# Second attention's maxima taken for two query tiles at once, on eight Trainium2 cores

## What was changed

Two row maxima become one. The low half of the array's rows takes query tile 2j from Q1 and the high half tile 2j+1 from a new copy Q2 (rows 64 to 127 of the query's high part), each with 64 rows of keys, into two neighbouring banks; one VectorE maximum reads both. This product leaves out the queries' low part, which the old one had in rows 64 to 127; it is used for the maximum alone, and the scores are made as before. The two banks are one buffer, so a pair waits for the maximum before it. ScalarE makes one more copy for each query, and the high part of every step of heads 0 to 6; VectorE still makes the low part of every eighth step. In the last head VectorE makes high and low parts of every third step. VectorE takes its maximum at step n and not n+1. Normalised tiles are transposed as each is ready, in all passes.

```diff
@@ -156,7 +156,7 @@
         MX1 = sb("MX1", [P, 4, USTEPS])
         MR = sb("MR", [P, TG])
         PH = sb("PH", [P, 8, GT], F16)
-        sb("BEYOND", [P, 952])
+        Q2 = sb("Q2", [P, 4, GT], F16)
         early = ExitStack()
         WST = sb("WST", [P, 4, 3, F0], F32, early)
         RGU = sb("RGU", [P, E1, 2 * I1], F32, early)
@@ -315,15 +315,12 @@
                 nc.vector.tensor_scalar(m.xn[:, i:i + 1, :], X[:, ds(g * TG + i, 1), :], m.mv[:, i, 0:1],
                                         m.rs[:, i:i + 1], ALU.subtract, ALU.mult).then_inc(m.sem["xn"], 1)
 
-        def norm_xn_wait(v, p, g):
-            v.wait_ge(chain(p).sem["xn"], (nf(p, g) + 1) * TG)
-
         def norm_transpose(pe, p, g, bank):
 
-            norm_xn_wait(pe, p, g)
             if nf(p, g):
                 pe.wait_ge(chain(p).sem["xt"], nf(p, g))
             for i in range(TG):
+                pe.wait_ge(chain(p).sem["xn"], nf(p, g) * TG + i + 1)
                 last = nc.tensor.transpose(PS[:, bank, i * P:(i + 1) * P], chain(p).xn[:, i, :], ID32[:, :])
             last.then_inc(chain(p).sem["xp"], 1)
 
@@ -1180,17 +1177,18 @@
 
         EARLY = 2
         early_q = {(28 + u, 1): u for u in range(EARLY)}
-        early_list = [(u, kc * TG + i) for kc in range(NG - 2) for u in range(EARLY) for i in range(TG)]
-        early_list += [(u, (NG - 2) * TG + i) for u in range(EARLY) for i in range(TG)]
-
-
-        early_count = {(35, 0): 2, (35, 1): 2, (36, 0): 2, (36, 1): 2, (38, 1): 4, (39, 1): 4, (40, 1): 3, (41, 1): 3,
-                       (42, 1): 2}
+        MPAIRS = NG * TG // 2
+        early_list = [(u, kc * 2 + j) for kc in range(NG - 2) for u in range(EARLY) for j in range(2)]
+        early_list += [(u, (NG - 2) * 2 + j) for u in range(EARLY) for j in range(2)]
+
+
+        early_count = {(35, 0): 1, (35, 1): 1, (36, 0): 1, (36, 1): 1, (38, 1): 2, (39, 1): 2, (40, 1): 1, (41, 1): 2,
+                       (42, 1): 1}
         early_m, taken = {}, 0
         for at, count in early_count.items():
             early_m[at] = early_list[taken:taken + count]
             taken += count
-        order = early_list + [(u, t) for u in range(HEADS) for t in range(USTEPS) if (u, t) not in early_list]
+        order = early_list + [(u, t) for u in range(HEADS) for t in range(MPAIRS) if (u, t) not in early_list]
         m_index = {at: t for t, at in enumerate(order)}
 
         def unit_step(n):
@@ -1200,8 +1198,10 @@
 
         def maximum_at(n):
 
-            at = unit_step(n + MLEAD)
-            return at if at and at not in early_list else None
+            if n % 2 or unit_step(n + MLEAD) is None:
+                return None
+            u, st = unit_step(n + MLEAD)
+            return None if (u, st // 2) in early_list else (u, st // 2)
 
         def round_at(uu):
 
@@ -1211,12 +1211,29 @@
 
             return uu + 2 if EARLY <= uu + 2 < HEADS else None
 
-        def on_act(st):
-            return st % 8 != 7
-
-        def by_act_of(step):
-
-            return 7 * (step // 8) + min(step % 8 + 1, 7)
+        def kind(step):
+
+            if step >= (HEADS - 1) * USTEPS:
+                return "pool" if step % 3 != 2 else "dve"
+            return "pool" if step % 8 != 7 else "sub"
+
+        def made(step, *kinds):
+
+            return sum(kind(t) in kinds for t in range(step + 1))
+
+        def high_wait(eng, s, step):
+
+            if kind(step) == "dve":
+                eng.wait_ge(s["phv"], made(step, "dve"))
+            else:
+                eng.wait_ge(s["pha"], made(step, "pool", "sub"))
+
+        def split_wait(eng, s, step):
+
+            if kind(step) == "pool":
+                eng.wait_ge(s["plp"], made(step, "pool"))
+            else:
+                eng.wait_ge(s["plv"], made(step, "sub", "dve"))
 
         def att1_ready(eng):
 
@@ -1232,10 +1249,11 @@
 
             a.wait_ge(s["qp"], u + 1)
             nc.scalar.copy(Q1[:, u % 4, :], PS[:, bank, :]).then_inc(s["qhi"], 1)
+            nc.scalar.copy(Q2[64:P, u % 4, :], PS[64:P, bank, :]).then_inc(s["qhi"], 1)
 
         def query_dve(v, s, u, bank):
 
-            v.wait_ge(s["qhi"], u + 1)
+            v.wait_ge(s["qhi"], 2 * u + 2)
             nc.vector.tensor_copy(QB[0:64, u % 4, :], Q1[0:64, u % 4, :])
             nc.vector.tensor_tensor(Q1[64:P, u % 4, :], PS[64:P, bank, :], Q1[64:P, u % 4, :],
                                     ALU.subtract).then_inc(s["qlo"], 1)
@@ -1243,20 +1261,22 @@
         def maximum_pe(pe, s, u, pos):
 
             t = m_index[u, pos]
-            kc, i = divmod(pos, TG)
+            kc, j = divmod(pos, 2)
             if pos == 0:
                 pe.wait_ge(s["qlo"], u + 1)
-            if t >= 2:
-                pe.wait_ge(s["mx"], t - 1)
-            nc.tensor.matmul(PS[:, M_BANK + t % 2, :], Q1[:, u % 4, i * P:(i + 1) * P], KA[:, kc * GT:(kc + 1) * GT],
-                             start=True, stop=True).then_inc(s["sm"], 1)
+            if t:
+                pe.wait_ge(s["mx"], t)
+            for half, q in enumerate((Q1, Q2)):
+                rows, i = slice(64 * half, 64 * half + 64), 2 * j + half
+                last = nc.tensor.matmul(PS[:, M_BANK + half, :], q[rows, u % 4, i * P:(i + 1) * P],
+                                        KA[rows, kc * GT:(kc + 1) * GT], start=True, stop=True)
+            last.then_inc(s["sm"], 1)
 
         def maximum_dve(v, s, u, pos):
 
             t = m_index[u, pos]
-            kc, i = divmod(pos, TG)
             v.wait_ge(s["sm"], t + 1)
-            nc.vector.reduce_max(MX1[:, u % 4, i * NG + kc:i * NG + kc + 1], PS[:, M_BANK + t % 2, :], AX.X)\
+            nc.vector.reduce_max(MX1[:, u % 4, 2 * pos:2 * pos + 2], PS[:, M_BANK:M_BANK + 2, :], AX.X)\
                 .then_inc(s["mx"], 1)
 
         def att1_early_pe(pe, s, r, half):
@@ -1269,8 +1289,8 @@
                 if m_index[u, pos] == 0:
 
                     pe.wait_ge(ffn_s["prod"], FFN_N)
-                if pos % TG == 0:
-                    pe.wait_ge(kv_s["free"], 2 * (pos // TG) + 1)
+                if pos % 2 == 0:
+                    pe.wait_ge(kv_s["free"], 2 * (pos // 2) + 1)
                 maximum_pe(pe, s, u, pos)
 
         def att1_early_act(a, s, r, half):
@@ -1313,8 +1333,8 @@
                         pe.wait_ge(s["mrow"], uu + 1)
                     if n >= 2:
 
-                        if on_act((n - 2) % USTEPS):
-                            pe.wait_ge(s["pha"], by_act_of(n - 2))
+                        if kind(n - 2) != "dve":
+                            pe.wait_ge(s["pha"], made(n - 2, "pool", "sub"))
                         else:
                             pe.wait_ge(s["p32"], n - 1)
                     bank = PS[:, S_BANK + st % 2, :]
@@ -1324,10 +1344,7 @@
                 if unit_step(n - AVLAG):
                     vu, vst = unit_step(n - AVLAG)
                     step = n - AVLAG
-                    if on_act(vst):
-                        pe.wait_ge(s["plp"], by_act_of(step))
-                    else:
-                        pe.wait_ge(s["plv"], step // 8 + 1)
+                    split_wait(pe, s, step)
                     if vst == 0 and vu:
                         pe.wait_ge(s["oev"], vu)
                     w = 2 * D1 + 1
@@ -1377,13 +1394,10 @@
                     a.wait_ge(s["st"], n + 1)
                     if n >= 4:
 
-                        if on_act((n - 4) % USTEPS):
-                            a.wait_ge(s["plp"], by_act_of(n - 4))
-                        else:
-                            a.wait_ge(s["plv"], (n - 4) // 8 + 1)
+                        split_wait(a, s, n - 4)
                     nc.scalar.activation(P32[:, st % 4, :], PS[:, S_BANK + st % 2, :], ACT.Exp,
                                          scale=SCALE1).then_inc(s["p32"], 1)
-                    if on_act(st):
+                    if kind(n) != "dve":
                         if n >= RP:
                             a.wait_ge(s["av"], n - RP + 1)
                         nc.scalar.activation(PH[:, st % RP, :], PS[:, S_BANK + st % 2, :], ACT.Exp,
@@ -1404,8 +1418,8 @@
                                     ALU.add).then_inc(s["xb"], 1)
             for n in range(HEADS * USTEPS):
                 st = n % USTEPS
-                if on_act(st):
-                    pool.wait_ge(s["pha"], by_act_of(n))
+                if kind(n) == "pool":
+                    high_wait(pool, s, n)
                     if n >= RP:
                         pool.wait_ge(s["av"], n - RP + 1)
                     nc.gpsimd.tensor_tensor(PL[:, st % RP, :], P32[:, st % 4, :], PH[:, st % RP, :],
@@ -1421,26 +1435,29 @@
             att1_ready(v)
             for n in range(-2 * USTEPS, (HEADS + 2) * USTEPS):
                 uu, st = divmod(n, USTEPS)
+                if maximum_at(n):
+                    maximum_dve(v, s, *maximum_at(n))
                 split = unit_step(n - SPLIT_LAG)
-                if split and not on_act(split[1]):
```

(14 more changed lines are left out.)

## The computation

```python
def _L1_attn_ref(x, Wq, Wkv, Wo, norm_w, norm_b, out_norm_w, out_norm_b):
    # x: (4, 256, 128) as written, called here with (2, 2048, 128); 8 heads of 64, one shared k and v
    xn = layer_norm(x, norm_w, norm_b)
    q = xn @ Wq
    kv = xn @ Wkv
    k, v = (kv[..., :DIM_HEAD], kv[..., DIM_HEAD:])
    q = q.reshape(b, n, HEADS, DIM_HEAD).transpose(0, 2, 1, 3) * SCALE
    sim = jnp.einsum('bhid,bjd->bhij', q, k) * COS_SCALE
    attn = jax.nn.softmax(sim.astype(jnp.float32), axis=-1).astype(sim.dtype)
    out = jnp.einsum('bhij,bjd->bhid', attn, v)
    out = out.transpose(0, 2, 1, 3).reshape(b, n, INNER)
    out = out @ Wo
    return layer_norm(out, out_norm_w, out_norm_b)

x = x + 0.5 * _L0_ffn_ref(_layernorm(x, axis=-1), ...)
x = x + _L0_attn_ref(_layernorm(x, axis=-1), ...)          # first attention
x = x + 0.5 * _L0_ffn_ref(_layernorm(x, axis=-1), ...)
x = x + 0.5 * _L1_ffn_ref(_layernorm(x, axis=-1), ...)     # mixture of experts
x = x + _L1_attn_ref(_layernorm(x, axis=-1), ...)          # second attention
x = x + 0.5 * _L1_ffn_ref(_layernorm(x, axis=-1), ...)
```

## Baseline

| | us |
|---|---|
| median of 3 runs | 1101.35 |
| the runs | 1101.33, 1101.35, 1112.54 |
| profiled execution, its own time | 1100.5 |
| span of its slowest core | 1098.5 |
| TensorE busy in the span | 954.8 (87%) |
| VectorE busy | 803.0 (73%) |
| ScalarE busy | 681.6 (62%) |
| GpSimd busy | 562.0 (51%) |

### Profiler output for the unedited kernel

One profiled execution on the slowest core, in us unless ns is written; L12 is line 12 of the kernel. 1 busy time (PEld: TensorE's weight loads), 2 busy tenths in 40 slices (PEclk: granted clock), 3 DMA queues, 4 the chain that ended last, 5 costly groups with the idle time before them and its releaser, 6 DMA issues. The chain is left out here.

```text
span 1098.5 us, 17194 instructions; the slowest of 8 cores (1091.2 to 1098.5 us)
## 1 busy us (share of the span) xinstructions
PE 954.8 (87%) x5806; PEld 415.5 (38%) x5806; DVE 803.0 (73%) x1389; ACT 681.6 (62%) x1170; POOL 562.0 (51%) x621
## 2 busy tenths in 40 slices
PE   5989899899899998999999999889967688888846
PEld 2434333333343333333333344343423245555522
DVE  4696678787878788888877555676357859888456
ACT  5856466666666666666666764455545268788923
POOL 4988433433533344334343464554634268787933
PEclk9999999999999999999999999999989779999967
DMA  8400100000000001000000000000000000000000
GB/s 237 131 1 1 30 1 1 9 21 1 1 21 10 1 1 30 1 1 1 1 1 1 1 1 1 1 1 1 1 1 1 0 1 2 1 1 1 2 0 10
DMA packets 20006, 14.57 MB, mean 13 GB/s; under 512 B 5040, under 2 KB 17232, under 8 KB 19920
## 3 DMA queue, kind: packets, MB, share of 16 engines
q1 hardware_dynamic: 19920, 13.48, 4.6%
HBM read 10.06 MB, written 0.26 MB: 9 GB/s over the span
## 5 line engine op out<-in xcount | busy, mean ns | idle before, releaser
L745 POOL TENSOR_TENSOR HL<-H,HH 128x512 f16<-128x512 f32 x256 | 301.0, 1178 | 377.4 <-ACT HH L715 375.0
L1595 DVE TENSOR_REDUCE MX<-PS 128x2 f32<-128x1024 f32 x128 | 155.8, 1217 | 13.6 <-PE PS L1577 13.6
L715 ACT CAST HH<-H 128x512 f16<-128x512 f32 x256 | 156.7, 612 | 14.3 <-DVE H L811 14.1
L708 ACT ACTIVATE SG<-PS 128x512 f32<-128x512 f32 x150 | 89.5, 597 | 110.2 <-PE PS L354 109.6
L1588 ACT ACTIVATE P<-PS 128x1024 f32<-128x1024 f32 x128 | 131.2, 1025 | 40.5 <-PE PS L1571 39.6
L803 DVE SCALAR_TENSOR_TENSOR SG<-SG,PS 128x512 f32<-128x512 f32 x150 | 102.8, 685 | 66.8 <-ACT SG L708 65.3
L1411 POOL TENSOR_TENSOR PL<-P,PH 128x512 f16<-128x512 f32 x112 | 133.5, 1217 | 35.0 <-ACT PH L1389 33.6
L811 DVE SCALAR_TENSOR_TENSOR H<-SG,PS 128x512 f32<-128x512 f32 x106 | 72.5, 684 | 94.1 <-PE PS L354 66.8
L705 ACT ACTIVATE SG<-PS 128x512 f32<-128x512 f32 x106 | 63.0, 594 | 79.6 <-PE PS L354 79.1
L815 DVE TENSOR_TENSOR H<-SG,PS 128x512 f32<-128x512 f32 x150 | 103.0, 687 | 5.2
L352 PE MATMUL PS<-XTH,WG 128*128 128x512 f16 x256 | 99.0, 387 | 8.3 <-issue 3.9
(11 more groups left out here) (255 smaller groups left out, 1872.8 us busy)
## 6 DMA issues: line engine op xcount, KB each, us to landing
WST<-in_L_ffn_Wg SPq DMA_DIRECT2D x8, 256.0 KB, 5.4
WST<-in_L_ffn_Wu SPq DMA_DIRECT2D x8, 256.0 KB, 5.6
WST<-in_L_ffn_Wd SPq DMA_DIRECT2D x8, 256.0 KB, 6.8
KR<-KQ SPq DMA_DIRECT2D x48, 32.0 KB, 1.9
QA<-KQ SPq DMA_DIRECT2D x48, 32.0 KB, 1.9
X<-in_L_attn_x SPq DMA_DIRECT2D x4, 256.0 KB, 7.5
RMD<-in_L_ffn_down_proj SPq DMA_DIRECT2D x1, 512.0 KB, 8.3
RWQ<-in_L_attn_Wq SPq DMA_DIRECT2D x1, 256.0 KB, 4.2
```

The costliest lines, as they stand in the source:

```text
L708: nc.scalar.activation(SG[:, n % 2, :], PS[:, ffn_bank(n, 0), :], ACT.Tanh, scale=0.5)\
L715: nc.scalar.copy(HH[:, m % 4, :], H32[:, m % 4, :]).then_inc(s["hi"], 1)
L745: nc.gpsimd.tensor_tensor(HL[:, m % 4, :], H32[:, m % 4, :], HH[:, m % 4, :], ALU.subtract).then_inc(s["h"], 1)
L1595: nc.vector.reduce_max(MX0[:, u % 2, i, 2 * pair:2 * pair + 2], PS[:, M0_BANK:M0_BANK + 2, :], AX.X)\
```

## A guess before measuring

VectorE set the pace in second-attention heads, ScalarE with VectorE's bursts the new floor, GpSimd the last head's limit. 10 us from heads, 3 from the last head, 1 from transposes and tail: 14 us less, 1087 us, between 1078 and 1097.

## On the chip

New time over old: 1.0079, so slower.

The kernel got slower: 1109.84 us (median of 20 runs) against 1101.24 us (median of 20 runs of the kernel before), ratio 1.0079 with a 95% interval of 1.0057 to 1.0101. A few runs of either kernel, in which the cores of one die or of both showed a lower clock, took up to 1208 us, and the ratios leave them out. The profiled execution's slowest core went from 1098.5 to 1108.0 us; the mean of the eight cores' spans went from 1095.6 to 1104.1 us.

The account below looks back on a forecast made before the run.

Parts of the forecast that it names:

- 1.6 us off each head: Second attention: a head at about 19.0 us, 1.6 less; over six and a half heads with maxima, 10 us.
- The prediction's own way to a slower kernel: Second attention: maxima lose their double buffer, stalling TensorE each pair; with ScalarE's added work, heads could take 21.8 us, kernel 1107.
- TensorE's load falls: Second attention's heads: row-tiled products overlap, 256 of 384 ns each covering only 50.4 us, so TensorE should lose load too.
- three equal ScalarE items: Per head, ScalarE gains two exponentials and one query copy, about 0.50 us each, 1.5 us together.
- 3.0 us of VectorE's work less: Per head of the second attention: 1.2 us less from maxima and 1.8 us less from casts, together 3.0 us.
- 1.8 us of casts: Per head of the second attention, two VectorE casts of 887 ns go, 1.8 us less.
- ScalarE's two added exponentials: Per head, about 0.50 us each; with the query copy they take ScalarE's load from about 17.0 to 18.5 us.
- 1.2 us of the wider maximum: Per head, sixteen VectorE maxima of 682 ns become eight of 1217 ns: 10.9 to 9.7 us, 1.2 less.
- The last head: No maxima there, GpSimd its limit; 14 GpSimd operations at 1.19 us become 10 or 11, giving some 3 us.
- the five of the prediction: Last head: ScalarE, 18.26 of 20 us busy, was to make five high parts fewer.
- finer waits of the transposes: Together with a shorter tail, they were to give about 1 us.

## Looking back

### Why the prediction was wrong

The main cause of the slower time is the pair of products with its one maximum, for which the two maximum banks are a single buffer. The prediction took 1.6 us off each head, 10 us in all, for a gain of 14 us; heads 0 to 6 grew by 3.6 us instead (143.8 to 147.4), and the first score came 5.5 us later. With the pairs alone the kernel took 1119.5 us, 18 above the 1101.6 of the kernel before in the same comparison; with everything else of the change and the old single maxima it took 1093.3 us. The pairs therefore cost about 16.6 us of the changed kernel's 1109.8 (1109.8 less 1093.3), and the rest gives about 8. These 16.6 us hold what came with the pairs, ScalarE's second query copy and VectorE's earlier turn for the maximum. Comparing the traces of the changed kernel and of that one without pairs, 6.1 us of it stand before the first score (887.8 against 881.7 us) and 8.9 us in heads 0 to 6 (147.4 against 138.5), each a mean over the eight cores; behind the heads 0.8 us come back. The time is that of the slowest core, and the cores also lie further apart with the pairs: 1099.9 to 1108.0 us against 1088.2 to 1090.6. No run tells why.

The prediction's own way to a slower kernel came to 1107 us, near the 1109.8, but partly by luck: it had all of the loss in heads of 21.8 us, and heads 0 to 6 took 21.1 us on average, with 5.5 of the 8.5 us ahead of them.

**The stretch ahead of the heads was left out of the sum.** The prediction counted only heads. But 14 of the pairs, 12 of them beside the first mixture of experts, are made before the first score, and the last of them stand on the path to it, because the first scores need the row of maxima (MR, scaled to MT). Two banks that held two single maxima in flight hold one pair. Pairs there took 1.93 us or more, 1.22 of maximum and 0.71 in which VectorE waited; in the kernel before the last four single maxima ran in 2.68 us, so 1.34 us for two tiles. With a second pair buffer for these 14 pairs alone the first exponential came 6.5 us earlier and the kernel took 1102.1 us. This is the largest single cause, and it is shown: it gave back 7.8 us, where the pairs cost 16.6. From the first of these maxima to the first exponential the kernel took 29.5 us before, 29.5 without the pairs, 34.2 with the whole change and 26.5 with the second buffer (means over the eight cores). The prediction named the lost double buffer as the way to a slower kernel, but put its price in the heads, where giving each bank its own maximum and wait gave nothing back (148.0 us for heads 0 to 6 against 147.4), though with 1.2 us more of VectorE's work a head. A true second pair buffer in the heads was not tried; all eight PSUM banks are in use there.

TensorE's clock is a part of that price. Early in the stretch, at a granted clock of 1.00 (2.4 GHz), a pair's two products took 0.39 us and its maximum came 1.70 us after the one before; at 0.50 (1.2 GHz) they took 0.61 us and 1.93 us. The changed kernel at the higher clock (core 4; the first line's columns: length, busy us and instructions of TensorE, its weight loads, VectorE, ScalarE and GpSimd, granted clock, DMA):

```profile
850.00:853.00 3.00, 1.08 (x5) 0.19 (x3) 2.51 (x4) 0.62 (x1) 1.15 (x1) 1.00 0.00 0
850.62 1.21 DVE L1279 TENSOR_REDUCE MX<-PS 128x2 f32<-128x1024 f32 x1
851.88 0.39 PE L1271 MATMUL PS<-KA,Q 64*128 64x512 f16 x2 [1.19 <-DVE MX L1279]
852.32 1.22 DVE L1279 TENSOR_REDUCE MX<-PS 128x2 f32<-128x1024 f32 x1 [0.49 <-PE PS L1271]
```

With the second buffer the maxima followed every 1.16 us although the clock was 0.50 there too. So the lone buffer costs some 0.5 us a pair at the higher clock and 0.8 at the lower. The clock was low in this stretch before the change as well: the means over the eight cores in 840 to 860, 860 to 880 and 880 to 900 us were 0.88, 0.58 and 0.75 before, 0.73, 0.52 and 0.60 after, and 0.80, 0.56 and 0.73 with the second buffer. TensorE, idle between the pairs, was less busy after (8.65 us of 860 to 880 against 11.88, core 4). How much of the 5.5 us by which the first score came later is the clock was not isolated.

**TensorE saved nothing.** The prediction took it that two 64-row products overlap and that TensorE's load falls. They do overlap, and the saving is lost at their borders. Where nothing waits, every step of the kernel before takes 1.00 us; after, steps with and without a pair take 1.20 and 0.80, again 2.00 us for two. The two products of a pair start 0.003 us apart, but the pair starts 0.124 us after the last small product where a full-height one started 0.030 after it, and the next product follows 0.32 us behind the pair's start and not 0.217 (the usual distances of the records). Together 0.44 us where two single products had 2 x (0.030 + 0.217), of which 2 x 0.030 would be there for the next product anyway: 0.41 against 0.43. The timeline of TensorE after (core 4):

```profile
955.58 0.19 PE L1357 MATMUL PS<-V,PL 128*128 128x65 f16 x1
955.70 0.39 PE L1271 MATMUL PS<-KA,Q 64*128 64x512 f16 x2
956.02 0.39 PE L1341 MATMUL PS<-Q,KA 128*128 128x512 f16 x1
...
956.79 0.19 PE L1357 MATMUL PS<-V,PL 128*128 128x65 f16 x1
956.82 0.38 PE L1341 MATMUL PS<-Q,KA 128*128 128x512 f16 x1
```

The Trainium skill, TensorE: Matmul & The Clock Gate, section Part 3: Packing small matmuls, says that products on different row groups run concurrently and start about 4 ns apart. This trace agrees with 3 ns.

**ScalarE's copy was taken as load, and it is latency.** The prediction charged the second query copy 0.5 us as one of three equal ScalarE items. Left out for four heads, it gave 0.7 us back in each (2.8 us in four), so about 4.2 of the 8.9 us for the six copies that stand in heads 0 to 5, an estimate from these four. It stands in series with the query's split, and ScalarE comes later to the exponentials behind it: the 0.7 us lie between the third and the fourth (2.2 us apart with the copy, 1.4 without). TensorE waits 0.94 us a head for ScalarE's copy of the last head's sums, but it does so without the second query copy too.

**The saved VectorE time was on the path for one half only.** The prediction expected 3.0 us of VectorE's work less to make a head 1.6 us shorter. VectorE's busy time did fall, from 106.2 to 85.9 us of 900 to 1020 us, some 3.5 us a head. The 1.8 us of casts came near to it: with the old maxima and ScalarE's high parts, heads 1, 3 and 5 went from 20.3 to 19.0 us and head 6 from 20.0 to 18.8, though heads 2 and 4, with the output's transposes and projection in them, stayed at 22.0. ScalarE's two added exponentials, the reason for which the prediction did not count the full saving, did no visible harm. The 1.2 us of the wider maximum gave little that can be seen: taking it back with two maxima to a pair, each with its own wait, cost 0.6 us in seven heads together.

**The last head was over-estimated.** The prediction gave it 3 us; it went from 19.5 to 19.2. Its sum took GpSimd for the limit and left out VectorE, which got high and low parts of five steps there. At the eleventh exponential the head was 0.6 us ahead of the kernel before, at the twelfth 0.7 us behind, because ScalarE waited 1.73 us for a low part at the end of 7.5 us of VectorE's work without a gap (core 4):

```profile
1040.31 1.38 DVE L1446 CAST PH<-P 128x512 f16<-128x512 f32 x1
1041.72 1.53 DVE L1452 TENSOR_TENSOR PL<-P,PH 128x512 f16<-128x512 f32 x1
```

```profile
1043.34 0.60 ACT L1398 ACTIVATE P<-PS 128x512 f32<-128x512 f32 x1 [1.73 <-DVE PL L1452]
```

ScalarE makes three high parts fewer there (14 to 11), not the five of the prediction. The gain that did come was in head 6. The finer waits of the transposes were not tried alone.

**What stays open** is the rest of the loss in the heads, some 4.7 us (8.9 less 4.2 for the copies). It does not stand in heads 2 and 4: without the copy they took 21.8 us, where the kernel without pairs took 22.0. Heads 3 and 5 took 20.55 us without the copy against 19.0. They are 0.4 us ahead of the kernel without pairs at the tenth exponential and 1.4 us behind at the thirteenth. In between VectorE has a row of work, every instruction behind the other, from the division of the head before (RC) to MT. The changed kernel's head 3 (core 4), with TensorE's wait at its end, and the same row of the kernel without pairs:

```profile
957.39 0.18 DVE L1475 RECIPROCAL RC<-OS 128x4 f32<-128x4 f32 x1
957.49 0.40 DVE L1476 TENSOR_TENSOR OT<-OS 128x256 f32<-128x256 f32 x1
957.91 1.35 DVE L1480 TENSOR_TENSOR AO<-OT,RC 128x256 f32<-128x256 f32 x1
959.19 1.21 DVE L1279 TENSOR_REDUCE MX<-PS 128x2 f32<-128x1024 f32 x1
960.32 1.21 DVE L1452 TENSOR_TENSOR PL<-P,PH 128x512 f16<-128x512 f32 x1
961.45 1.21 DVE L1279 TENSOR_REDUCE MX<-PS 128x2 f32<-128x1024 f32 x1
962.59 0.16 DVE L1460 TENSOR_REDUCE MR<-MX 128x4 f32<-128x16 f32 x1
962.78 1.07 DVE L1463 TENSOR_SCALAR MT<-MR 128x4 f16<-128x4 f32 x1
```

```profile
963.91 0.40 PE L1328 MATMUL PS<-ID,MT 128*32 128x128 f16 x4 [0.80 <-DVE MT L1463]
```

```profile
949.85 0.18 DVE L1469 RECIPROCAL RC<-OS 128x4 f32<-128x4 f32 x1
...
953.27 0.68 DVE L1446 TENSOR_TENSOR PL<-P,PH 128x512 f16<-128x512 f32 x1
...
954.78 0.21 DVE L1457 TENSOR_SCALAR MT<-MR 128x4 f16<-128x4 f32 x1
```

The row takes 6.5 us where it took 5.1, and the difference is in two instructions, the low part (1.21 against 0.68 us) and MT (1.07 against 0.21). With the whole change TensorE starts 0.05 us after MT in heads 1, 3 and 5, so it waits for it; without the pairs MT had been ready for 1.1 us. This points to the row as the place of the remaining loss; no run took it away alone.

Taking the maximum one turn later made heads 1, 3 and 5 1.3 us shorter and heads 2 and 4 1.8 us longer, with the same sum, so the order decides in which head the time is lost and not how much. That the coarse grain of a pair (two tiles at once, every second step) is behind it is argued, not shown.

### What to carry to other kernels

Before joining two products into one pair over both halves of a double buffer, look for the stretch where nothing else hides the round trip: there a pair costs its maximum plus the refill, and an idle bank buys it back. Time a row-tiled pair inside its real stream of full-height products, from the start of the product ahead to the start of the one behind; the overlap of the two alone says nothing of the saving. And when a change has two independent halves, run each alone: here one was worth about 8 us and the other cost twice that.

### What the runs showed of the hardware

A row-tiled pair among full-height products started 0.124 us behind the product ahead, against 0.030 for a full-height one, and the next one started 0.32 us behind it, against 0.217. Its own two products started 0.003 us apart.

VectorE's operation on four elements a partition (MT, the row of maxima scaled) took 0.18 to 0.25 us in each of the eight heads before and up to 1.08 us after (core 4). In head 3, in the rows above, it runs from 962.78 to 963.85 us, while one of GpSimd's subtractions runs from 962.67 to 963.83; in head 2 it ended at 941.37 us and GpSimd at 941.34. Without the pairs it started 0.18 us before the end of such a subtraction, at 954.96 us, and ended at 954.99. VectorE's low part at 960.32, which has two inputs in the on-chip memory like GpSimd's, took 1.21 us beside GpSimd, and 0.68 us at 948.34, where GpSimd was idle for most of it; in the kernel before it took 1.44 to 1.53 us in 11 of 16 cases. The Trainium skill, GPSIMD Engine Reference, section 8. Key points, says that GpSimd shares its memory interfaces with VectorE and that they contend when VectorE has two such inputs or runs in a mode with two ports. The trace agrees for the low part. MT has one such input, and no run here shows in which mode it ran.
